# A graph layer on eight cores: a new load phase and a new order of hub work

## The chip, the cores and the metric

One Trainium2 chip, all 8 cores. Each core computes 4 of the 32 samples and exchanges nothing with the others. The metric is device time in microseconds (us) of the slowest core.

## The reference

For each sample `x` (256 x 1024), with `adj` (256 x 256) used as the weight of both layers:

```
h   = max(layernorm(x), 0)
fv  = mean of h over the 256 rows                       # one value per column, 1024
sim = outer(fv, fv) / ||fv||^2
adjacency[i] = the columns ranked 2 to 9 in row i of sim, made symmetric, diagonal 1
gc(x, W, b)  = (adjacency / degree) @ (x @ W.T + b)
out = x + gc(relu(gc(h, adj, b1)), adj, b2)
```

Each row of `sim` is `fv` times a positive number, so all rows name the same columns, except that the first of the ranking drops out. Eight columns (the hubs) are linked to all; every other column is linked to the eight and to itself. The products with the adjacency are therefore sums over eight columns plus the column itself; only the hubs' own columns need the sum over all.

## The kernel before

A core holds its samples n = 0 to 3 in halves k or m = 0, 1 of 128 rows: a tile is (n, k), 128 x 1024. Five engines work in program order, tied by semaphores.

**Load phase.** SyncE issues the adjacency (L326) and the eight tiles of x (L323). VectorE builds an identity, takes row scales of the adjacency (`row_scales`), then for each tile: statistics in two halves (`bn_part` L689) and their join (L694), the reciprocal of the standard deviation that ScalarE took (L702), three Newton steps and a shift (L707 to L722). ScalarE scales the weights (L488), copies their transposes back (L494), and normalises each tile (`h_tile` L513). TensorE runs small warm-up matmuls (`warm` L1089), transposes the weights, and then takes product 1 (`gemm1` L1027): in fp32 for samples 0 and 1, in three fp16 products of high and low parts for samples 2 and 3. One fp32 128x512 matmul of the program is two records in the trace. The fp16 weights come from `w_split` (L380, L383), the high and low parts of h from POOL (`h_high` L411, `h_low` L416), the high ones of sample 3 from VectorE (L782).

**Hubs.** Column sums of h (`colsum` L995) go to VectorE's `rank` (L735 to L748), which finds the hub indices of all samples. ScalarE sets product 1 aside from PSUM to `g_f` (`set_aside` L520). There are three PSUM units, so a product can start only when an earlier one is set aside or output. A `gather` copies the eight hub columns of a sample from `g_f` by registers: ScalarE for sample 0 (L578), POOL for the others (L311). `bias1(n)` (L770, L774) sums them on VectorE. ScalarE then applies relu and bias to the eight (`excess` L543) and to the tiles (`g_tile` L535). `g_high` (L551 on ScalarE, L795 on VectorE) and `g_low` (L802) split g into fp16 parts. POOL's `hub_values` (L423 to L430) and `set_hubs` (L438) compute the hubs' own columns and write them into `g_split` by eight copies.

**Product 2 and output.** `gemm2` (L1051) of sample n waits for `set_hubs(n)`; a sample is 24 matmuls of 128x512, twelve for each half m. VectorE adds `x` plus the second bias (`add_bias2`, L788, two on POOL L445) and product 2 (`output` L811), and SyncE stores. VectorE's order at the end is `bias1(3)`, output (0,0), (0,1), low part (2,0), output (1,0), low part (2,1), output (1,1), low part (3,0), output (2,0), low part (3,1), and the outputs (2,1), (3,0), (3,1).

## Time and profile before

| | |
|---|---|
| time, median of 3 runs | 83.64 us (83.61 to 85.34) |
| the profiled execution | 83.86 us, span of its slowest core 81.9 us |
| spans of the eight cores | 79.6 to 81.9 us |
| busy share of the span | PE 76%, DVE 71%, ACT 55%, POOL 43% |
| idle time of PE ahead of product 2 | 8.7 us, released by POOL's `g_split` L438 |
| granted TensorE clock, core by core | 0.930 to 0.948 |

PE is TensorE's matmuls, DVE VectorE, ACT ScalarE, POOL GpSimd. The clock is the share of full speed that was granted to TensorE. Times in an order of time are us from the start of the span, and a busy time of several instructions in one row reaches from the first start to the last end.

### The profile page before, as it was taken

How to read it: one execution, taken by the hardware profiler on the slowest of the kernel's cores; microseconds unless marked ns; L12 is line 12 of the kernel's file. 1: busy time of each engine (PE TensorE's matmuls, PEld its weight loads, DVE VectorE, ACT ScalarE, POOL GpSimd, SP SyncE). 2: the span in 40 equal slices, each digit the busy share in tenths (PEclk: the TensorE clock that was granted, in tenths of full speed). 3: DMA queues.
4: the chain of work that ended last, by engine and by line, in shares of the span. 5: the costliest groups of instructions: out<-in, count | busy, mean ns of one | idle time of the engine just before them, and what ended most of it. 6: DMA issues, size and time to landing. Idle time of an engine off the chain costs nothing.

```text
span 81.9 us, 1171 instructions; the slowest of 8 cores (79.6 to 81.9 us)
## 1 busy us (share of the span) xinstructions
PE 62.2 (76%) x290; PEld 30.1 (37%) x290; DVE 58.2 (71%) x157; ACT 45.3 (55%) x89; POOL 34.8 (43%) x109
## 2 busy tenths in 40 slices
PE   0299919999999999999959000799999699689700
PEld 0298813444343345644413000233444244134500
DVE  5663799949999899978496897332589977906700
ACT  2514262772779984986999999999960000000000
POOL 4012710018639979934007889984000580410000
PEclk9999995699999999999999996556999999999996
DMA  0769987960000000000000000000335650653470
GB/s 7 138 238 338 324 300 240 286 274 36 0 0 0 8 0 0 0 0 4 0 0 4 0 0 0 0 0 8 156 146 210 256 244 16 256 242 120 161 269 0
DMA packets 3026, 8.77 MB, mean 107 GB/s; under 512 B 324, under 2 KB 840, under 8 KB 3016
## 3 DMA queue, kind: packets, MB, share of 16 engines
q1 hardware_dynamic: 3008, 8.65, 30.1%
q8 instruction: 4, 0.07, 0.3%
q14 instruction: 6, 0.05, 0.2%
q10 hardware_dynamic: 8, 0.00, 0.0%
HBM read 4.46 MB, written 4.19 MB: 106 GB/s over the span
## 4 chain that ended last, share of the span: by engine, by line
PE 26%; DVE 21%; ACT 16%; issue 13%; DMA 8%; POOL 7%; POOLq 3%; SPq 1%; ACTq 0%; DVEq 0%
PE ps_ring L1051 19%; DMA x_sb<-x 8%; PE ps_ring L1027 7%; DVE stats L689 6%; ACT g_f L520 5%; ACT h_f L513 5%; DVE g_split L802 4%; POOL g_split L438 3%; DVE h_split L782 3%; ACT g_f L535 2%; ACT fv L501 2%; DVE h_f L811 2%; POOL u L426 1%; DVE nrm L707 1%; POOL hub_p L311 1%
## 5 line engine op out<-in xcount | busy, mean ns | idle before, releaser
L1051 PE MATMUL ps_ring<-g_split,w_t 128*128 128x512 f16 (+1 forms) x102 | 23.6, 395 | 8.7 <-POOL g_split L438 8.7
L1051 PEld LDWEIGHTS ps_ring<-g_split,w_t 128*128 128x128 f16 x102 | 10.3, 103 | 21.9 <-issue 13.0
L1027 PE MATMUL ps_ring<-h_f,w_t 128*128 128x512 f32 x32 | 16.7, 666 | 2.0 <-ACT h_f L513 2.0
L811 DVE SCALAR_TENSOR_TENSOR h_f<-ps_ring,sc,x_sb 128x512 f32<-128x512 f32 (+1 forms) x17 | 12.0, 717 | 8.0 <-PE ps_ring L1051 7.9
L689 DVE BATCH_NORM_STATS2 stats<-x_sb 128x6 f32<-128x512 f32 x16 | 10.8, 679 | 1.8 <-DMA x_sb<-x 1.8
L438 POOL COPY g_split<-u_split 128x4 f16 x32 | 6.7, 276 | 11.5 <-DVE g_split L802 11.0
L1027 PE MATMUL ps_ring<-h_split,w_t 128*128 128x512 f16 x48 | 10.7, 379 | 0.9 <-ACT g_f L520 0.9
L513 ACT ACTIVATE h_f<-x_sb,nmr,rstd 128x1024 f32<-128x1024 f32 x8 | 9.9, 1239 | 1.6 <-DVE nmr L722 1.3
L802 DVE SCALAR_TENSOR_TENSOR g_split<-g_f,q,g_split 128x1024 f16<-128x1024 f32 x8 | 10.2, 1279 | 0.6 <-ACT g_split L551 0.4
L1027 PEld LDWEIGHTS ps_ring<-h_f,w_t 128*128 128x128 f32 x32 | 6.3, 208 | 9.8 <-issue 9.8
L535 ACT ACTIVATE g_f<-g_f,bq,sc 128x1024 f32<-128x1024 f32 x8 | 9.8, 1234 | 0.0
L416 POOL TENSOR_TENSOR h_split<-h_f,h_split 128x1024 f16<-128x1024 f32 x4 | 8.9, 2227 | 0.8 <-DVE h_split L782 0.6
L520 ACT ACTIVATE g_f<-ps_ring 128x1024 f32<-128x1024 f32 x8 | 7.9, 1009 | 0.0
L1027 PEld LDWEIGHTS ps_ring<-h_split,w_t 128*128 128x128 f16 x48 | 4.6, 99 | 6.5 <-ACT g_f L520 1.3
L311 POOL COPY hub_p<-g_f 128x2 f32 x24 | 3.7, 209 | 7.1 <-ACT g_f L520 5.8
L551 ACT ACTIVATE g_split<-g_f,q 128x1024 f16<-128x1024 f32 x6 | 6.7, 1146 | 0.0
L507 ACT ACTIVATE std<-meanvar,eps_t 128x1 f32<-128x1 f32 x8 | 2.3, 293 | 5.7 <-DVE meanvar L694 5.7
L1089 PE MATMUL ps_ring<-ident 128*128 128x128 f32 x26 | 5.2, 378 | 0.0
L1089 PEld LDWEIGHTS ps_ring<-ident 128*128 128x128 f32 x26 | 4.9, 289 | 0.1
L788 DVE TENSOR_SCALAR x_sb<-x_sb,bias_t 128x1024 f32<-128x1024 f32 x6 | 4.2, 744 | 0.0
L995 PE MATMUL ps_cs<-h_f,onehot 128*32 128x256 f32 x64 | 4.1, 384 | 0.0
L426 POOL TENSOR_SCALAR u<-g_sum,d_sum 128x1 f32<-128x1 f32 x8 | 3.4, 445 | 0.4
(92 smaller groups left out, 60.3 us busy)
## 6 DMA issues: line engine op xcount, KB each, us to landing
x_sb<-x SPq DMA_DIRECT2D x8, 512.0 KB, 11.1
out<-h_f SPq DMA_DIRECT2D x6, 512.0 KB, 2.7
out<-h_f SPq DMA_DIRECT2D x3, 256.0 KB, 2.3
adj_sb<-adj SPq DMA_DIRECT2D x1, 256.0 KB, 3.0
out<-h_f SPq DMA_DIRECT2D x2, 128.0 KB, 2.2
bias_rows<-b ACTq DMA_DIRECT2D x2, 1.0 KB
```

Of the source, the lines that this page charges most:

```text
L416: pool.tensor_tensor(h_split[:, n, 1, k], h_f32[:, n, k], h_split[:, n, 0, k], ALU.subtract).then_inc(s_hlo[n][k], 1)
L438: ins = pool.tensor_copy(g_split[:, n, :, :, bass.ds(v, 1)], u_split[:, n])
L513: nc.scalar.activation(h_f32[:, n, k], x_sb[:, n, k], ACT.Relu, bias=nmr[:, n, k:k + 1], scale=rstd[:, n, k:k + 1], accum_out=h_sum[:, k, ...
L520: nc.scalar.activation(g_f32[:, n, m], unit("gemm1", n, m)[:, :, :].rearrange("p a n -> p (a n)"), ACT.Copy).then_inc(s_aside[n][m], 1)
L535: nc.scalar.activation(g_f32[:, n, m], g_f32[:, n, m], ACT.Relu, bias=bq[:, n, m:m + 1], scale=sc1[:, m, 0:1], accum_out=g_sum[:, n, m:m + ...
L551: nc.scalar.activation(g_split[:, n, 0, m], g_f32[:, n, m], ACT.Identity, bias=q8[:, n, m:m + 1]).then_inc(s_ghi[n][m], 1)
L689: c.mark(V.bn_stats(stats[:, n, k, hf], x_sb[:, n, k, hf * HALF:(hf + 1) * HALF]))
L802: V.scalar_tensor_tensor(g_split[:, n, 1, m], g_f32[:, n, m], q8[:, n, m:m + 1], g_split[:, n, 0, m], ALU.add, ALU.subtract).then_inc(s_gl ...
L811: V.scalar_tensor_tensor(result[:, n, m, cols], place(n, m, cols), sc2[:, m:m + 1], x_sb[:, n, m, cols], ALU.mult, ALU.add).then_inc(s_o[n ...
L1027: ins = MM(unit("gemm1", n, m)[:, hf], w[:, m * P:(m + 1) * P], src[:, hf * HALF:(hf + 1) * HALF], start=k == 0 and z == 0, stop=k == KT - ...
L1051: ins = MM(place(n, m, cols), w[:, m * P:(m + 1) * P], src[:, cols], start=z == 0, stop=z == len(terms) - 1)
L1089: MM(ps_ring[2][:, 0, 0:P], ident[:, :], ident[:, :], start=True, stop=True)
```

## The change

- SyncE issues only x; ScalarE's queue issues the adjacency ahead of the two biases.
- POOL scales the weights (`w_scale`) and takes the Newton steps and the shift of tiles (0,1), (1,0), (1,1), (2,0), (2,1) (`norm`, four dependent instructions each). VectorE keeps those of (0,0), (3,0), (3,1) and all statistics and reciprocals; the row scales are woven into the first tile's steps.
- TensorE: five wide warm-up matmuls (128x512, reading x) take the place of seven small ones; bias and bound transposes move.
- The fp16 high parts of sample 3's h move from VectorE to ScalarE.
- Set-asides (0,0), (0,1), (2,0) move from ScalarE to VectorE.
- `add_bias2`: sample 0 moves from POOL to VectorE, ahead of `bias1(0)`; samples 2 and 3 move from VectorE to the end of ScalarE's work; those of sample 1 stand between low parts.
- `excess` comes behind the `g_tile` of its sample. POOL takes hub values and columns of sample 0 ahead of the gather of sample 2, and the gather of sample 3 ahead of the columns of sample 1.

The diff, cut to its core:

```diff
-        PE_ORDER = (("bias",), ("warm", 6), ("weights",), ("bound_row",), ("warm", 7),
...
+        PE_ORDER = (("warm", 6), ("bias",), ("warm_wide", 4), ("weights",), ("warm_wide", 1),
...
+        NORM_ON_POOL = TILES[1:6]
...
-            sp.dma_start(adj_sb[:, :, :], adj.rearrange("(m p) s -> p m s", p=P)).then_inc(in_adj, 16)
...
+            def w_scale():
+
+                pool.wait_ge(s_wscale, 1)
+                for m in range(KT):
+                    pool.tensor_scalar(w_scaled[:, m], adj_sb[:, m], setup[:, WSC, m:m + 1], None, ALU.mult
+                                       ).then_inc(s_wscaled, 1)
+
+            def norm(n, k):
+
+                y, a, b = (nrm[:, n, z, k:k + 1] for z in range(3))
+                r = rstd[:, n, k:k + 1]
+                pool.wait_ge(s_inv, TURN[n, k] + 1)
+                link(pool.tensor_scalar(a, meanvar[:, n, k, 1:2], EPS, y, ALU.add, ALU.mult))
+                link(pool.tensor_scalar(b, a, y, -0.5 * HS ** -2, ALU.mult, ALU.mult))
+                link(pool.tensor_scalar(r, b, 1.5, y, ALU.add, ALU.mult))
+                pool.tensor_scalar(nmr[:, n, k:k + 1], meanvar[:, n, k, 0:1], r, -1.0, ALU.mult, ALU.mult
+                                   ).then_inc(s_norm[TURN[n, k]], 1)
...
+            w_scale()
             bound()
+            for tile in NORM_ON_POOL:
+                norm(*tile)
             w_split()
             scales()
-            add_bias2(0, 0)
-            add_bias2(0, 1)
...
-            hubs = [None] + [hub_registers(pool, n) for n in range(1, 3)]
+            hubs = [None, hub_registers(pool, 1)]
             gather(pool, pool.tensor_copy, hubs[1], 1)
-            gather(pool, pool.tensor_copy, hubs[2], 2)
             hubs[0] = hub_registers(pool, 0)
+            hubs += [hub_registers(pool, n) for n in (2, 3)]
             hub_values(0)
             set_hubs(0, hubs[0])
-            hubs.append(hub_registers(pool, 3))
+            gather(pool, pool.tensor_copy, hubs[2], 2)
+            hub_values(1)
             gather(pool, pool.tensor_copy, hubs[3], 3)
-            hub_values(1)
             set_hubs(1, hubs[1])
...
+            act.dma_start(adj_sb[:, :, :], adj.rearrange("(m p) s -> p m s", p=P)).then_inc(in_adj, 16)
...
+            def set_aside(n, m):
+
+                dve.wait_ge(s_gemm1, GEMM1_ORDER.index((n, m)) + 1)
+                V.tensor_copy(g_f32[:, n, m], unit("gemm1", n, m)[:, :, :].rearrange("p a n -> p (a n)")
+                              ).then_inc(s_aside[n][m], 1)
...
+            def warm_wide(count):
+
+                pe.wait_ge(x_in[0][0][0], 16)
+                for _ in range(count):
+                    MM(ps_ring[2][:, 0], ident[:, :], x_sb[:, 0, 0, 0:HALF], start=True, stop=True)
```

Three places in the engines' own order. TensorE from its first instruction, before (`ident` alone is the small warm-up, `w_scaled` the weight transposes, `bias_rows` and `setup` the bias and bound transposes, `h_f` product 1 of sample 0):

```order
L1068 MATMUL ps_mv<-ident,bias_rows 128x4
L1089 MATMUL ps_ring<-ident 128x128 x6
L985 MATMUL ps_ring<-ident,w_scaled 128x128 x4
L1058 MATMUL ps_mv<-ident,setup 1x128
L1089 MATMUL ps_ring<-ident 128x128 x7
L1027 MATMUL ps_ring<-h_f,w_t 128x512 x4
L1063 MATMUL ps_mv<-bound_row,ones 128x2
L1027 MATMUL ps_ring<-h_f,w_t 128x512 x4
```

and in the changed kernel:

```order
L1142 MATMUL ps_ring<-ident 128x128 x6
L1121 MATMUL ps_mv<-ident,bias_rows 128x4
L1148 MATMUL ps_ring<-x_sb,ident 128x512 x4
L1038 MATMUL ps_ring<-ident,w_scaled 128x128 x4
L1148 MATMUL ps_ring<-x_sb,ident 128x512
L1080 MATMUL ps_ring<-h_f,w_t 128x512 x4
L1111 MATMUL ps_mv<-ident,setup 1x128
L1080 MATMUL ps_ring<-h_f,w_t 128x512 x4
L1116 MATMUL ps_mv<-bound_row,ones 128x2
```

Wide warm-ups stand on both sides of the weight transposes, and the bound's two steps moved behind halves of product 1. VectorE behind the ranking, before (`flags` ends the ranking's doubts, `x_sb` is `add_bias2`, `hub_sum` and `bq` are `bias1`, `g_split` high and low parts of sample 0):

```order
L759 TENSOR_SCALAR flags<-best,hubs 4x1
L788 TENSOR_SCALAR x_sb<-x_sb,bias_t 128x1024
L770 TENSOR_REDUCE hub_sum<-hub_p 128x2
L774 TENSOR_SCALAR bq<-hub_sum,sc,b1p 128x1 x2
L788 TENSOR_SCALAR x_sb<-x_sb,bias_t 128x1024
L770 TENSOR_REDUCE hub_sum<-hub_p 128x2
L774 TENSOR_SCALAR bq<-hub_sum,sc,b1p 128x1 x2
L795 TENSOR_SCALAR g_split<-g_f,q 128x1024
L802 SCALAR_TENSOR_TENSOR g_split<-g_f,q,g_split 128x1024
```

and now:

```order
L790 TENSOR_SCALAR flags<-best,hubs 4x1
L821 TENSOR_SCALAR x_sb<-x_sb,bias_t 128x1024 x2
L801 TENSOR_REDUCE hub_sum<-hub_p 128x2
L805 TENSOR_SCALAR bq<-hub_sum,sc,b1p 128x1 x2
L814 COPY g_f<-ps_ring 128x1024
L801 TENSOR_REDUCE hub_sum<-hub_p 128x2
L805 TENSOR_SCALAR bq<-hub_sum,sc,b1p 128x1 x2
L828 TENSOR_SCALAR g_split<-g_f,q 128x1024
L835 SCALAR_TENSOR_TENSOR g_split<-g_f,q,g_split 128x1024
```

Two adds stand ahead of the first `bias1`, and a set-aside (`g_f`) between the two. ScalarE behind its gather of sample 0, before (`gt` is `excess`, `g_f<-g_f` a `g_tile`, `g_f<-ps_ring` a set-aside, `g_split` a high part):

```order
L543 ACTIVATE gt,gt_sum<-hub_p,bq,sc 128x8 x2
L535 ACTIVATE g_f,g_sum<-g_f,bq,sc 128x1024 x2
L520 ACTIVATE g_f<-ps_ring 128x1024 x2
L543 ACTIVATE gt,gt_sum<-hub_p,bq,sc 128x8 x2
L535 ACTIVATE g_f,g_sum<-g_f,bq,sc 128x1024
L520 ACTIVATE g_f<-ps_ring 128x1024
L535 ACTIVATE g_f,g_sum<-g_f,bq,sc 128x1024
L551 ACTIVATE g_split<-g_f,q 128x1024
L520 ACTIVATE g_f<-ps_ring 128x1024
L551 ACTIVATE g_split<-g_f,q 128x1024
```

and now:

```order
L553 ACTIVATE g_f,g_sum<-g_f,bq,sc 128x1024 x2
L561 ACTIVATE gt,gt_sum<-hub_p,bq,sc 128x8 x2
L538 ACTIVATE g_f<-ps_ring 128x1024
L553 ACTIVATE g_f,g_sum<-g_f,bq,sc 128x1024
L538 ACTIVATE g_f<-ps_ring 128x1024
L553 ACTIVATE g_f,g_sum<-g_f,bq,sc 128x1024
L561 ACTIVATE gt,gt_sum<-hub_p,bq,sc 128x8 x2
L569 ACTIVATE g_split<-g_f,q 128x1024 x2
L538 ACTIVATE g_f<-ps_ring 128x1024
```

The excess is behind the tiles, one set-aside is gone, and the last set-aside, of (3,1), is behind both high parts of sample 1.

## Rows read from the trace of the kernel before

**Rows 1.** Stages: window, length, busy us (instructions) by engine; clock, DMA share, GB/s.

```profile
12.00:18.00 6.00, 5.93 (x11) 2.60 (x12) 4.52 (x20) 3.55 (x7) 0.00 (x0) 0.72 0.82 278
...
42.00:52.00 10.00, 2.97 (x13) 1.23 (x14) 7.91 (x12) 10.00 (x21) 7.88 (x25) 0.89 0.00 1
52.00:60.00 8.00, 8.00 (x27) 3.08 (x26) 3.28 (x7) 8.00 (x15) 3.70 (x24) 0.70 0.17 68
```

**Rows 2.** Waits, longest first: engine, line, what it waited for; us, times, longest.

```profile
PE ps_ring L1051 <- POOL g_split L438: 8.7, 3, 6.9
```

**Rows 3.** Order of time, TensorE: start, us, line, operands, [idle before].

```profile
3.78 2.93 PE L1089 MATMUL ps_ring<-ident 128*128 128x128 f32 x12
6.70 1.12 PE L985 MATMUL ps_ring<-ident,w_scaled 128*128 128x128 f32 x4
...
7.83 2.26 PE L1089 MATMUL ps_ring<-ident 128*128 128x128 f32 x14
12.07 5.37 PE L1027 MATMUL ps_ring<-h_f,w_t 128*128 128x512 f32 x8 [1.98 <-ACT h_f L513]
...
17.68 3.70 PE L1027 MATMUL ps_ring<-h_f,w_t 128*128 128x512 f32 x8
...
65.57 5.34 PE L1051 MATMUL ps_ring<-g_split,w_t 128*128 128x512 f16 x24 [0.71 <-POOL g_split L438]
```

**Rows 4.** Order of time, VectorE, around the ranking.

```profile
28.13 3.25 DVE L782 CAST h_split<-h_f 128x1024 f16<-128x1024 f32 x2
31.30 0.42 DVE L735 MAX8 best_q<-ps_cs 100x8 f32<-100x256 f32 x1
...
37.17 0.17 DVE L770 TENSOR_REDUCE hub_sum<-hub_p 128x2 f32<-128x16 f32 x1 [0.69 <-ACT hub_p L578]
```

**Rows 5.** Order of time, POOL.

```profile
18.06 0.26 POOL L400 TENSOR_SCALAR sc<-setup 128x2 f32<-128x2 f32 x1 [7.54 <-DVE setup L684]
...
23.77 1.04 POOL L411 CAST h_split<-h_f 128x1024 f16<-128x1024 f32 x1 [1.87 <-ACT h_f L513]
...
30.86 4.59 POOL L416 TENSOR_TENSOR h_split<-h_f,h_split 128x1024 f16<-128x1024 f32 x2 [0.63 <-DVE h_split L782]
...
43.55 1.61 POOL L311 COPY hub_p<-g_f 128x2 f32 x8 [5.75 <-ACT g_f L520]
...
45.61 1.03 POOL L426 TENSOR_SCALAR u<-g_sum,d_sum 128x1 f32<-128x1 f32 x2
...
48.14 3.51 POOL L438 COPY g_split<-u_split 128x4 f16 x8 [0.17 <-POOL u_split L430]
...
54.06 1.05 POOL L438 COPY g_split<-u_split 128x4 f16 x8 [0.18 <-POOL u_split L430]
```

**Rows 6.** Order of time, ScalarE.

```profile
41.08 1.91 ACT L520 ACTIVATE g_f<-ps_ring 128x1024 f32<-128x1024 f32 x2
42.89 0.38 ACT L543 ACTIVATE gt<-hub_p,bq,sc 128x8 f32<-128x8 f32 x1
...
43.64 1.23 ACT L535 ACTIVATE g_f<-g_f,bq,sc 128x1024 f32<-128x1024 f32 x1
...
58.45 2.19 ACT L551 ACTIVATE g_split<-g_f,q 128x1024 f16<-128x1024 f32 x2
```

**Rows 7.** Order of time, VectorE, hub work and outputs.

```profile
42.98 1.28 DVE L802 SCALAR_TENSOR_TENSOR g_split<-g_f,q,g_split 128x1024 f16<-128x1024 f32 x1
...
45.84 2.73 DVE L788 TENSOR_SCALAR x_sb<-x_sb,bias_t 128x1024 f32<-128x1024 f32 x4
...
59.59 0.75 DVE L811 SCALAR_TENSOR_TENSOR h_f<-ps_ring,sc,x_sb 128x512 f32<-128x512 f32 x1 [0.47 <-PE ps_ring L1051]
...
76.20 1.73 DVE L811 SCALAR_TENSOR_TENSOR h_f<-ps_ring,sc,x_sb 128x512 f32<-128x512 f32 x3 [0.61 <-PE ps_ring L1051]
```

**Rows 8.** The chain that ended last, its first transfers: start, us, what.

```profile
0.75 0.44 SPq L326
...
1.24 6.17 DMA x_sb<-x
```

168 lines of the change are left out of this document (97 added, 71 removed), and 4 rows, old and new, of the table PE_ORDER.

## The prediction

> **What bounds the kernel now.** Times are us from the start of the span, of core 4 in the profiled execution (83.86 us, span 81.9; 1.95 lie outside the span). The median of the runs shown is 83.64, so the profiled one is 0.2 slow; the sum below is made on the profiled one and the 0.2 is taken off at the end.
>
> I read the stages first. In 42 to 52 TensorE is busy for 2.97 of 10 us, in 52 to 60 for all 8 but at a granted clock of 0.70 [rows 1]. So there is a hole before the second product, and a slow start behind it. The waits name the hole: product 2 waits 8.7 us for POOL's hub columns, 6.9 of it at once [rows 2]. Then POOL's order of time: its eight gather copies for sample 2 could not start before 43.55, after 5.75 idle, because ScalarE's set-aside of product (2,1) ended only at 43.0 [rows 5, 6]; `hub_values(0)` is queued behind them, and the columns of sample 0 were set at 51.65. Those eight copies took 3.51 us there and 1.05 for the next sample [rows 5]: VectorE was running `g_low(1,0)` and others [rows 7], and the POOL copies end as these do. The low parts of sample 0 were there at 44.26 [rows 7], 7.4 us before the columns. TensorE's first stretch shows the other loss: eight matmul records from 12.07 took 5.37 us, the next eight of the same form 3.70 [rows 3], with a clock of 0.72 in 12 to 18 [rows 1].
>
> From the second set of outputs on, VectorE leads: the last piece of output (0,1) starts at 59.59 and ends at 60.34, and the last write ends at 77.93 [rows 7], 17.6 later, through a row of low parts, outputs, hub columns and products that the change leaves in its order.
>
> **The change part by part.** *(a) Start.* `x(0,0)` landed at 7.41 [rows 8], behind 256 KB of adjacency on the same queue. Now it is issued first. At the least it gains the 0.49 between the two issues [rows 8] (6.9); at the most a third of its 6.17 us, as 256 of the 768 KB no longer lie ahead of it (5.35). I take 6.4, nearer the first. The Trainium skill (DMA: Bandwidth & Descriptors, Issuing engines are not separate DMA queues) says that transfers issued by different engines interleave on the same 16 engines and save only issue time, which speaks against the second queue: by it the landing is 6.9; no row of before shows two large queues at once.
>
> TensorE then does four wide warm-up matmuls (eight records). They can start at 6.9 (six small ones end at 6.71 [rows 3], the bias transpose takes 0.2). A record costs 0.46 at full clock (3.70 / 8) and 0.92 at half. The small ones took 0.24 each at first and 0.16 later [rows 3], so the first wide ones are slow too; I take 0.6 on average: 11.7. Four transposes (1.12 in the row; I take 0.8 behind the wide ones) and a fifth wide one (0.9) give a first product at 13.4, against 12.07. Its operands are ready: statistics 1.5, row maximum 0.7, eight small steps 1.1 put the scales at 9.7, ScalarE's h(0,0) at 11.1, POOL's scaled weights (two quarters of the 1.04 of a 1024-wide cast, with overhead 0.4 each) at 10.5, and the copy back at 13.1. At full clock product one then takes 3.7, not 5.37: 17.1, plus the bound transpose 17.4, where before the next block began at 17.68 [rows 3]. **Gain 0.3**, no more: what the clock gives, the warm-ups mostly eat.
>
> *(b) Newton steps on POOL.* Four dependent steps cost about 0.33 each there (0.26 in the row and the hand-over [rows 5]), 1.3 against 1.0 on VectorE; they lie beside the next tile's statistics. h(0,1) is ready at about 16.7 (VectorE reaches the reciprocal at 13.4, POOL ends at 14.8, ScalarE has the deviation of (1,1) in front until 15.3). TensorE asks for it at 17.4: hidden, by 0.7. Later tiles have more cover, since TensorE needs 3.7 for a sample's products and the column sums besides, VectorE 3.3 for its two tiles. Behind the five tiles on POOL are queued the weight split (2.0, at the cast's rate), the scales (1.7) and the casts of sample 2, which begin at 26.0 rather than 23.77 [rows 5].
>
> *(c) Ranking.* It started at 31.30, held by VectorE's cast of h(3,1), which ended at 31.38 with the first one stretched: 3.25 for two [rows 4] while POOL's 2.14 us subtraction ran. The casts go to ScalarE; the column sums are complete at about 30.5. **Gain 0.8**: hubs at about 34.0 for 34.73.
>
> *(d) Up to the columns of sample 0.* POOL's last subtraction, over at 35.45 before (30.86 plus 4.59 [rows 5]), ends at 36.8 now. Two `add_bias2` of VectorE stand ahead of `bias1(0)`, and like the cast in (c) I let them wait for POOL: 36.8 + 1.4 = 38.2, `bias1(0)` at 38.9; before it began at 37.17 [rows 4] and ended at 37.83. **Loss 1.0**. ScalarE: two `g_tile` at 1.25 [rows 6] end at 41.5; `excess(0)` (0.75, from 42.89 to 43.64 [rows 6]) at 42.2. VectorE: set-aside (2,0), `bias1(1)` 0.6, then 0.7 + 1.2 + 0.7 + 1.2 for high and low parts and 0.2 of hand-overs. The set-aside reads PSUM: bounds are 0.7 (a 1024-wide add in SBUF, 2.73 for four) and 1.5 (two 512-wide outputs at 0.75 [rows 7]); I take 1.25. Low parts at 44.8. The Trainium skill (VectorE: DVE Perf Modes, Why PSUM operands drop a tier) has fp32 with a PSUM operand at one element a cycle, so a figure in the upper half; at 0.7 all of this would be 0.5 earlier. POOL's `hub_values(0)` lies beside the low parts; the eight copies need 1.05 plus 0.3 to start: **columns at 46.1**, for 51.65.
>
> *(e) From there to output (0,1).* What is late next is not TensorE but `bias1(3)`, which stands ahead of output (0,0) on VectorE. ScalarE after 41.5: excess 0.75, set-aside 0.95, g_tile 1.25, set-aside 0.95, g_tile 1.25, excess 0.75, two high parts 2.15, set-aside (3,1) 1.0 [rows 6]: 50.5. POOL gathers sample 3 only then: 0.4 to start, 1.05, and up to 1.3 under `g_low(1,1)`, of which I take 0.8: 52.8; `bias1(3)` 53.5. Four outputs at 0.67 end at **56.2**, for 60.34. The product of sample 0 (24 matmuls, 5.34 for a later sample [rows 3]) is over at 51.4, or 53.1 if the clock is low at first: hidden. The columns of sample 1 follow the gather, at 53.9, earlier than 55.1 (54.06 plus 1.05 [rows 5]).
>
> *(f) To the end.* VectorE's order is as before: 17.6 more, 73.8 for 77.93. **The sum is 4.1 off.** The second product keeps up: columns at 53.9 give (1,0) at 56.6, asked for after `g_low(2,0)` at 57.4. The four adds moved to ScalarE's end start at 61.3 (two more rounds of two tiles, an excess and two high parts, 5.4 each, after 50.5) and the first is done at 62.4; output (2,0) wants it at 62.6. This margin is thin.
>
> Off the 4.1 I take 0.7. TensorE is now idle for two to three microseconds before the columns of samples 0, 1 and 2, where it was busy before; a stretch at half clock as long as the one in 12 to 18 (0.28 of 6 us, doubled: 3.4 us) costs 1.7 on the path, and I charge it with 0.4. The three margins above (0.7, 0.8, 0.2 us) I charge with 0.3. Left is 3.4: 83.86 - 3.4 - 0.2 = **80.2 us**, 4% faster.
>
> **The rivals.** *Rival 1, the clock.* The idle time in (f) puts the products of samples 1, 2 or 3 at half clock. For it: a hole of 1.98 us ahead of 12.07 was followed by 5.37 for 3.70, and the hole ahead of product 2 by a clock of 0.70 [rows 1, 3]. Against it: the hole is shared out now. One such stretch adds 1.7: 81.9. From 6.8 us at half clock on the path the 3.4 are gone; if both last samples run so throughout, their 48 matmuls cost twice 5.34 more, less about 1 of idle time between them: **89.9, slower than before**.
>
> *Rival 2, the start.* If x lands at 6.9 and the wide warm-ups all run at 0.92, they end at 14.3 and the first product starts at 16.0: 2.6 late, less nothing later, since TensorE is dense up to the ranking. 82.8.
>
> *Rival 3, early columns buy little.* The gather of sample 3, not the columns of sample 0, decides (e). If ScalarE's late set-aside is 1.5 later than summed, or POOL's copies are stretched as in 48.14 (3.51 for 1.05 [rows 5]), output (0,1) ends at about 58: 81.9, within 2%.
>
> *Rival 4, the port.* If VectorE's statistics hold back POOL's steps as its adds and low parts did (1.03 for two steps of 0.25 [rows 5]), each Newton step takes up to 0.6. POOL then needs 2.4 per tile, more than VectorE's 1.65, and ends the fifth 3.2 late, and with it the subtractions and adds of (d): 83.4. Against it, the scales from 18.06 on ran at 0.26 under statistics [rows 5].
>
> *Rival 5, clean.* No friction, set-aside at 0.7: 79.1.
>
> **How the numbers follow.** My forecast 0.50, rival 1 with one stretch 0.14 and in its slower form 0.03, rival 2 0.07, rival 3 0.12, rival 4 0.05, rival 5 0.09. The range reaches from the clean case past rivals 1 and 3: 79.0 to 82.3, 0.85 in all, leaving rivals 2 and 4 and the slow form of 1 outside. A measurement of this kernel tells about 2% from no change, that is below 82.0 or above 85.3. Faster are the forecast, rival 5 and two thirds of rivals 1 and 3: 0.76. Within 2% lie the rest of these and most of 2 and 4: 0.19. Slower by over 2%: 0.05, the slow form of 1 and a mishap in 2 or 4.
>
> **What would show it.** First product at 13.4 and its eight records in 3.7; `bias1(0)` at 38.9 behind two adds that wait for POOL; hub columns of samples 0 and 1 at 46.1 and 53.9; output (0,0) starting at 53.5 right behind `bias1(3)`; last write at 73.8 to 74.6. Wrong would be: the ranking later than before, a clock below 1.00 from 56 on, VectorE waiting for ScalarE's adds, or an output (0,0) that waits for TensorE.

## The result and the profile after

The changed kernel takes **85.25 us** (median; 85.19 to 85.39), the kernel before 83.62 beside it. The ratio is 1.0232, with a 95% interval of 1.0172 to 1.0291: slower, where 80.2 us was forecast. Whether it is slower by more than 2% the interval leaves open. In some executions the cores of one die run at a lower granted clock and take some per cent longer; the ratios are made of the undisturbed executions alone, and where half or more of a kernel's were disturbed, its undisturbed times stand beside the median.

| | before | after | forecast |
|---|---|---|---|
| profiled execution, us | 83.86 | 85.29 | |
| its span, us | 81.9 | 83.4 | |
| first product starts | 12.07 | 16.97 | 13.4 |
| ranking starts | 31.30 | 34.00 | 30.5 |
| hub columns of sample 0 set | 51.65 | 49.5 | 46.1 |
| output (0,1) ends | 60.34 | 59.39 | 56.2 |
| last write of an output ends | 77.93 | 79.47 | 73.8 |

The before column is core 4, as in the rows; the after column is core 6, the slowest after the change. The stages are read first, as in [rows 1]: window, length, busy us of PE, PEld, DVE, ACT, POOL, then clock, DMA share and GB/s.

```profile
12.00:18.00 6.00, 6.00 (x15) 2.55 (x15) 1.89 (x6) 0.96 (x3) 1.10 (x5) 1.00 0.89 298
42.00:52.00 10.00, 7.35 (x35) 3.16 (x33) 6.68 (x12) 10.00 (x20) 6.05 (x27) 1.00 0.00 0
52.00:60.00 8.00, 5.89 (x28) 2.56 (x27) 7.08 (x12) 8.00 (x15) 5.24 (x22) 1.00 0.14 54
60.00:70.00 10.00, 6.77 (x27) 2.55 (x26) 6.35 (x8) 7.96 (x12) 3.12 (x13) 0.83 0.42 169
```

The hole in 42 to 52 has closed, from 2.97 busy us to 7.35, and the clock in 52 to 60 is 1.00 instead of 0.70. The hub order did what it says. The new loss is on either side of it: ahead of 17, and in 60 to 70 at a clock of 0.83.

The waits (engine, line, what it waited for; us, times, longest) and the page's DMA issues (KB, us to landing) name the first:

```profile
PE ps_ring L1104 <- POOL g_split L457: 8.8, 4, 3.2
PE ps_mv L1121 <- DMA bias_rows<-b: 3.1, 1, 3.1
```

```profile
adj_sb<-adj ACTq DMA_DIRECT2D x1, 256.0 KB, 7.3
```

Product 2's wait for hub columns is as long in sum as in [rows 2], but in four pieces of at most 3.2. New is a wait of 3.1 us for the biases, 1 KB in two transfers. The adjacency landed 7.3 us after its issue; in the kernel before that took 3.0.

TensorE in order of time, for [rows 3]:

```profile
3.65 2.90 PE L1142 MATMUL ps_ring<-ident 128*128 128x128 f32 x12 [3.65 <-DVE rows_used L666]
9.69 0.26 PE L1121 MATMUL ps_mv<-ident,bias_rows 4*128 4x4 f32 x1 [3.14 <-DMA bias_rows<-b]
9.88 5.96 PE L1148 MATMUL ps_ring<-x_sb,ident 128*128 128x512 f32 x8
15.68 0.60 PE L1038 MATMUL ps_ring<-ident,w_scaled 128*128 128x128 f32 x4
16.11 1.02 PE L1148 MATMUL ps_ring<-x_sb,ident 128*128 128x512 f32 x2
16.97 3.69 PE L1080 MATMUL ps_ring<-h_f,w_t 128*128 128x512 f32 x8
...
49.66 5.34 PE L1104 MATMUL ps_ring<-g_split,w_t 128*128 128x512 f16 x24 [2.65 <-POOL g_split L457]
57.12 5.34 PE L1104 MATMUL ps_ring<-g_split,w_t 128*128 128x512 f16 x24 [2.11 <-POOL g_split L457]
...
65.81 6.94 PE L1104 MATMUL ps_ring<-g_split,w_t 128*128 128x512 f16 x24 [3.23 <-POOL g_split L457]
73.59 5.36 PE L1104 MATMUL ps_ring<-g_split,w_t 128*128 128x512 f16 x30 [0.84 <-POOL g_split L457]
```

Everything up to the first product stands in a row behind the bias transpose at 9.69. The first product itself takes 3.69, on all eight cores, instead of the 5.37 of [rows 3]. But in the kernel before only cores 4 and 7 had the 5.37; the other six took 3.67 already, so on them the wide warm-ups had nothing to win. Later one product of 24 matmuls takes 6.94 for 5.34, behind an idle time of 3.23.

What makes up that idle time shows on POOL and VectorE, in order of time:

```profile
63.34 0.93 POOL L457 COPY g_split<-u_split 128x4 f16 x7 [5.10 <-DVE g_split L835]
64.49 1.17 POOL L457 COPY g_split<-u_split 128x4 f16 x1 [0.21 <-issue]
```

```profile
64.33 1.27 DVE L835 SCALAR_TENSOR_TENSOR g_split<-g_f,q,g_split 128x1024 f16<-128x1024 f32 x1
68.63 0.75 DVE L844 SCALAR_TENSOR_TENSOR h_f<-ps_ring,sc,x_sb 128x512 f32<-128x512 f32 x1 [3.03 <-PE ps_ring L1104]
```

Eight copies set the hub columns of sample 2. Seven run in one piece. Ahead of the eighth stands 0.21 us in which POOL waited for nothing that the profile shows. In that time VectorE's next low part began, at 64.33, and the last copy, 0.20 long elsewhere, took 1.17, until the low part was over. The product started late, and VectorE waited 3.03 for it. How much of that is the copy, and how much the slow product, is taken apart in Experiment 6.

### The profile page after: what moved, and what is told of

It is laid out like the page before. It is cut to its first block, busy times and chain, and to the rows that moved or that the text cites. A ratio compares the mean times of both kernels' runs of the same rounds, so it can differ in the third digit from the quotient of the medians.

```text
span 83.4 us, 1158 instructions; the slowest of 8 cores (78.0 to 83.4 us)
## 1 busy us (share of the span) xinstructions
PE 63.3 (76%) x286; PEld 29.5 (35%) x286; DVE 54.1 (65%) x136; ACT 46.9 (56%) x90; POOL 39.8 (48%) x129
## 4 chain that ended last, share of the span: by engine, by line
PE 41%; DVE 17%; issue 11%; ACT 10%; DMA 9%; POOL 5%; ACTq 1%; POOLq 1%; DVEq 0%
PE ps_ring L1080 15%; PE ps_ring L1104 12%; DMA bias_rows<-b 9%; PE ps_ring L1148 8%; ACT g_f L553 5%; PE ps_cs L1048 5%; DVE h_f L844 4%; DVE g_split L835 4%; POOL g_split L457 4%; DVE x_sb L821 2%; ACT g_f L538 2%; DVE rank_idx L779 2%; ACT gt L561 1%; ACT g_split L569 1%; POOL hub_p L313 1%
## 5 line engine op out<-in xcount | busy, mean ns | idle before, releaser
L1104 PE MATMUL ps_ring<-g_split,w_t 128*128 128x512 f16 (+1 forms) x102 | 23.0, 385 | 8.8 <-POOL g_split L457 8.8
L1104 PEld LDWEIGHTS ps_ring<-g_split,w_t 128*128 128x128 f16 x102 | 10.1, 101 | 21.6 <-issue 12.5
L844 DVE SCALAR_TENSOR_TENSOR h_f<-ps_ring,sc,x_sb 128x512 f32<-128x512 f32 (+1 forms) x17 | 11.6, 713 | 6.6 <-PE ps_ring L1104 6.5
L1080 PE MATMUL ps_ring<-h_f,w_t 128*128 128x512 f32 x32 | 14.9, 605 | 0.0
L457 POOL COPY g_split<-u_split 128x4 f16 x32 | 5.3, 231 | 11.0 <-DVE g_split L835 10.6
L1080 PEld LDWEIGHTS ps_ring<-h_f,w_t 128*128 128x128 f32 x32 | 5.7, 190 | 7.5 <-issue 6.8
L1148 PE MATMUL ps_ring<-x_sb,ident 128*128 128x512 f32 x10 | 7.0, 851 | 0.0
L313 POOL COPY hub_p<-g_f 128x2 f32 x24 | 5.6, 288 | 0.8 <-ACT g_f L538 0.8
L382 POOL TENSOR_SCALAR w_scaled<-adj_sb,setup 128x256 f32<-128x256 f32 x2 | 1.9, 934 | 8.4 <-DVE setup L697 8.4
L1142 PE MATMUL ps_ring<-ident 128*128 128x128 f32 x12 | 2.9, 432 | 3.6 <-DVE rows_used L666 3.6
L538 ACT ACTIVATE g_f<-ps_ring 128x1024 f32<-128x1024 f32 x5 | 5.0, 1013 | 0.0
L390 POOL TENSOR_SCALAR nrm<-meanvar,nrm 128x1 f32<-128x1 f32 x5 | 1.3, 267 | 6.4 <-DVE nrm L732 6.2
```

Source lines behind the costliest of these rows:

```text
L457: ins = pool.tensor_copy(g_split[:, n, :, :, bass.ds(v, 1)], u_split[:, n])
L538: nc.scalar.activation(g_f32[:, n, m], unit("gemm1", n, m)[:, :, :].rearrange("p a n -> p (a n)"), ACT.Copy).then_inc(s_aside[n][m], 1)
L844: V.scalar_tensor_tensor(result[:, n, m, cols], place(n, m, cols), sc2[:, m:m + 1], x_sb[:, n, m, cols], ALU.mult, ALU.add).then_inc(s_o[n ...
L1080: ins = MM(unit("gemm1", n, m)[:, hf], w[:, m * P:(m + 1) * P], src[:, hf * HALF:(hf + 1) * HALF], start=k == 0 and z == 0, stop=k == KT - ...
L1104: ins = MM(place(n, m, cols), w[:, m * P:(m + 1) * P], src[:, cols], start=z == 0, stop=z == len(terms) - 1)
L1148: MM(ps_ring[2][:, 0], ident[:, :], x_sb[:, 0, 0, 0:HALF], start=True, stop=True)
```

## The experiments

The median of the kernel before moved between 83.4 and 84.4 us from one set of runs to the next, so ratios to it stand beside the medians. The changed kernel ran in a set of its own: a step from its 85.25 us is up to 1 us larger by the ratios than by the medians.

### 1 and 2. The two halves apart

`e4_hub_only` is the kernel before with only the hub work's new order. From it come adds, casts and set-asides on their new engines; the load phase is untouched:

```diff
+                if then == TILES[5]:
+                    set_aside(0, 0)
             norm(*LAST)
-            h_high(3, 0)
-            h_high(3, 1)
+            set_aside(0, 1)
             rank()
             doubts()
-            add_bias2(1, 0)
+            add_bias2(0, 0)
+            add_bias2(0, 1)
             bias1(0)
...
```

> The kernel before with the new hub order alone: set-asides (0,0), (0,1), (2,0) on VectorE, high parts of sample 3 on ScalarE, adds moved, excess behind the tiles, POOL's new order of gathers, hub values and columns; the load phase (queues, warm-ups, Newton steps on VectorE, scaled weights on ScalarE) is that of before. If the hub part of the prediction holds and only its start failed: first product at 12.0, columns of sample 0 at about 44.5 to 46 for 51.7, output (0,0) from 52 on, 81.2 us (80.5 to 82.3) for 83.62. If the new hub order itself costs (its gather of sample 3 and the low clock behind the shared-out idle time): 83.5 us or more.

Measured: 80.45 us (79.76 to 81.08), ratio 0.951 (0.939 to 0.964). The hub half of the forecast holds, 0.75 us better than its mark. The first product started at 11.6 to 13.0 on the eight cores, hub columns were there for product 2 at 44.6 to 46.7. What the changed kernel has on top of it costs 4.8 us, or 7% by the ratios. That is the new load phase together with what its added instructions do to POOL's place in its program: 1.4 of it is the held copy (Experiment 6).

`e3_one_queue` is the changed kernel with the adjacency back on SyncE's queue, ahead of x:

```diff
+            sp.dma_start(adj_sb[:, :, :], adj.rearrange("(m p) s -> p m s", p=P)).then_inc(in_adj, 16)
             for n in range(B):
                 load(n)
...
-            act.dma_start(adj_sb[:, :, :], adj.rearrange("(m p) s -> p m s", p=P)).then_inc(in_adj, 16)
             act.dma_start(bias_rows[0:KT, :], b1.rearrange("(m p) -> m p", p=P)).then_inc(in_small, 16)
```

> The changed kernel with the adjacency back on SyncE's queue ahead of x (the biases alone on ScalarE's). Theory A: the biases land before 4, x(0,0) at 6.4 to 7.4 as before, the first product at 14.0, 82.3 us (81.8 to 83.5), within 0.5 of the run with the biases first on two queues: what the second queue was to give is at most its half microsecond. Theory C: clearly faster than the run with the biases first, 81 us or less, since x no longer shares.

Measured: 83.75 us (82.85 to 84.69), ratio 0.994 (0.988 to 1.000). The biases landed at 3.4 to 3.7 instead of 6.7 to 9.8, x(0,0) at 6.6 to 7.9 instead of 4.9 to 6.9, and the first product came at 13.0 to 15.1, for 12.0 to 17.0. The second queue cost 1.5 us net (2.9% by the ratios), although x came earlier by it. The kernel stayed 0.25 us above the expected range; Theory C is out.

### 3 and 4. Biases ahead of the adjacency on the second queue

`e1_bias_first` keeps two queues and moves only the order on ScalarE's; `e2_small_warm` also replaces the five wide warm-ups by seven small ones:

```diff
-            act.dma_start(adj_sb[:, :, :], adj.rearrange("(m p) s -> p m s", p=P)).then_inc(in_adj, 16)
             act.dma_start(bias_rows[0:KT, :], b1.rearrange("(m p) -> m p", p=P)).then_inc(in_small, 16)
             act.dma_start(bias_rows[KT:2 * KT, :], b2.rearrange("(m p) -> m p", p=P)).then_inc(in_small, 16)
+            act.dma_start(adj_sb[:, :, :], adj.rearrange("(m p) s -> p m s", p=P)).then_inc(in_adj, 16)
```

```diff
-        PE_ORDER = (("warm", 6), ("bias",), ("warm_wide", 4), ("weights",), ("warm_wide", 1),
+        PE_ORDER = (("warm", 6), ("bias",), ("weights",), ("warm", 7),
```

> The changed kernel with one edit: ScalarE's queue issues the two biases first and the adjacency behind them. Theory A (the biases, 1 KB each, land only at 9.6 behind 256 KB of adjacency, and TensorE's bias transpose holds the wide warm-ups, the weight transposes and so all of product 1 behind it): the biases land before 4, the wide warm-ups start with x at 6.9 and not at 9.9, the first product starts at 13.5 to 14.5 and not at 16.97; everything behind it moves by as much, so 82.0 us (81.5 to 83.0) for 85.25. Theory B (the five wide warm-ups are the cost, wherever they start, because their clock is low): they take as long or longer, the first product starts at 15.5 or later, and the time is 84 us or more. Theory C (x and the adjacency on two queues slow each other down): no change in when x lands, 6.8, and 85.2 us.

> As the run with the biases first, and the five wide warm-ups taken out again: six small ones, bias transpose, weight transposes, seven small ones, as before the change. Theory A by itself: TensorE waits for the scaled weights, which POOL has at 11.8 (two scalings of 0.93), then transposes and small warm-ups at a low clock: first product at about 16, no better than the changed kernel, 84 to 85 us; with the biases early, the wide warm-ups cost nothing but fill this wait. Theory B: without them the first product starts at 12.5 to 13.5 and the time falls to 81 us.

Measured: 87.79 us (86.39 to 88.03; its one undisturbed execution took 86.39) and 88.25 us (87.15 to 88.83; undisturbed 87.15 to 88.25), ratio 1.054 (1.043 to 1.064). All expected times for them were lower. My first theory fell. The biases did land at 3.7 to 5.7, but the adjacency, issued two small transfers later, was now the late one:

```profile
adj_sb<-adj ACTq DMA_DIRECT2D x1, 256.0 KB, 10.5
```

The row scales and the weights wait for it, and the first product came at 14.7 to 18.2, with small warm-ups at 17.3 to 19.1. x, at 3.9 to 6.8, had gone ahead of it on the shared engines. The late biases were one symptom of what is wrong with the second queue, and curing it alone moves the lateness to something more important.

### 5. Each part of the load phase alone, on the hub version

In this order: `e6_hub_two_queues`, the adjacency first on ScalarE's queue; `e7_hub_wide`, four and one wide warm-ups; `e8_hub_newton_pool`, the Newton steps of five tiles on POOL.

```diff
-            sp.dma_start(adj_sb[:, :, :], adj.rearrange("(m p) s -> p m s", p=P)).then_inc(in_adj, 16)
...
+            act.dma_start(adj_sb[:, :, :], adj.rearrange("(m p) s -> p m s", p=P)).then_inc(in_adj, 16)
             act.dma_start(bias_rows[0:KT, :], b1.rearrange("(m p) -> m p", p=P)).then_inc(in_small, 16)
```

```diff
-        PE_ORDER = (("bias",), ("warm", 6), ("weights",), ("bound_row",), ("warm", 7),
+        PE_ORDER = (("bias",), ("warm", 6), ("warm_wide", 4), ("weights",), ("bound_row",), ("warm_wide", 1),
```

```diff
             bound()
+            for tile in NORM_ON_POOL:
+                norm(*tile)
             w_split()
...
-                newton_a(*tile)
+                here = tile not in NORM_ON_POOL
+                if here:
+                    newton_a(*tile)
```

> The version with only the new hub order (80.45 us before), with one edit: the adjacency goes out first on ScalarE's queue instead of first on SyncE's. Theory 'two queues starve the small ones' (the adjacency shares the 16 engines with x and lands at 6 to 8 us instead of 3.5 to 4.3, the biases behind it at 7 to 10): everything of TensorE's start that stands behind the bias transpose and the row scales comes 3 to 4 us late, x(0,0) 0.5 to 1.5 us early, the first product at 14.5 to 16.5 instead of 11.6 to 13.0: 82.5 to 84.5 us. Rival 'the order of TensorE is at fault, not the queues' (only with the wide warm-ups behind the bias transpose do the late biases matter): 80 to 81.2 us.

> The version with only the new hub order (80.45 us), with the four and one wide warm-up matmuls of the new load phase in place of the seven small ones; queues, Newton steps and scaled weights as before. The ten records start when x(0,0) lands (6.6 to 8.0 us) and took 7 us in the runs with them. Theory 'wide warm-ups cost' : the first product moves from 11.6 to 13.0 to 13.3 to 15.0 us, and what its faster clock gives back (3.70 instead of 5.37 us, on the cores that had the slow one) leaves 0 to 1.5 us of loss: 80.5 to 82. Rival 'the wide ones are paid back in full or more': 79.5 to 80.4.

> The version with only the new hub order (80.45 us), with the Newton steps of tiles (0,1) to (2,1) on POOL as in the new load phase, and nothing else of it. My prediction had this hidden (about 0): 80.0 to 80.9 us. Rival 'it is part of what the load phase costs' (POOL's weight split, scales and casts of sample 2 queued behind the steps end 2 us later, the subtraction of (3,1) with them, and the two adds of VectorE behind it wait): bias sums of sample 0 1.5 to 2 us later, 81.5 to 82.5. A third way: 20 more instructions in POOL's program move the 0.2 us gap into another group of copies, and those are held under VectorE's low part: 1.2 us more.

Measured for `e6_hub_two_queues`: 84.68 us (84.14 to 85.02), ratio 1.018 (1.011 to 1.024), 4.2 us on top of 80.45 for one moved transfer, 6.7% by the ratios. The first product came at 14.3 to 17.5, as late as expected or later. Its TensorE, core 1, and the first wait of VectorE:

```profile
9.62 0.24 PE L1075 MATMUL ps_mv<-ident,bias_rows 4*128 4x4 f32 x1 [9.62 <-DMA bias_rows<-b]
9.79 2.93 PE L1096 MATMUL ps_ring<-ident 128*128 128x128 f32 x12
...
17.42 2.81 PE L1034 MATMUL ps_ring<-h_f,w_t 128*128 128x512 f32 x6 [1.51 <-ACT h_f L504]
```

```profile
9.90 0.16 DVE L658 COPY bias_t<-ps_mv 128x4 f32<-128x4 f32 x1 [6.38 <-PE ps_mv L1075]
```

Here the biases hold two engines, since VectorE copies them before it touches x. The small warm-ups have nothing wide behind them, so the rival (only the wide ones make the late biases matter) is out.

`e7_hub_wide`: 84.84 us (83.44 to 86.12; undisturbed 83.44 to 83.81), ratio 1.005 (0.999 to 1.011). The first product came at 15.1 to 17.7, later than either way had it. The expectation missed an order: in this version ScalarE copies the weights back ahead of h(0,0), and with the transposes behind the wide warm-ups, h(0,0) waits for both. The run shows that the wide ones at this place cost about 3 us there (5% by the ratios), not what they cost alone.

`e8_hub_newton_pool`: 80.66 us (79.31 to 80.87), of which one execution, 79.31, was undisturbed. In the whole time no difference to 80.45 is shown. Core by core there is one. Its VectorE on core 2:

```profile
28.69 0.43 DVE L754 MAX8 best_q<-ps_cs 100x8 f32<-100x256 f32 x1 [2.80 <-PE ps_cs L1021]
...
33.16 4.02 DVE L809 TENSOR_SCALAR x_sb<-x_sb,bias_t 128x1024 f32<-128x1024 f32 x2
```

The ranking is 0.8 us earlier than on the same core of `e4_hub_only`, with the same first product (11.6 and 11.7), but POOL's subtractions end later, and the two adds of VectorE, 0.75 each elsewhere, end with them. `bias1(0)` begins at 37.10 for 35.97 there, and output (0,1) ends 43.6 after the first product for 42.5. So the Newton steps are not hidden when the first product is on time: they cost 1.1 us up to the outputs. 0.3 of it comes back at the end, where the rest takes 17.2 for 17.5. The third way of the expectation came out in part: the gap did move, to behind the eighth copy of sample 2, where it holds none of them.

### 6. The held copy

Twelve, then 20, one-column memsets on POOL ahead of the hub copies of sample 2, where it idles 5 us:

```diff
             hub_values(2)
+            idle_fill(20)
             set_hubs(2, hubs[2])
```

> The changed kernel with twelve one-column memsets on POOL behind its hub values of sample 2, where POOL idles 5 us anyway. In the changed kernel the eighth copy of sample 2's hub columns started 0.21 us after the seventh with nothing to wait for, and so fell under VectorE's low part of (3,0): it ended 1.2 us late, and the product behind it ran at half clock. Theory 'place in POOL's program' (the 0.21 us is POOL fetching instructions at a fixed place in its program; the change moved the place into these copies): the memsets move it away, the eight copies take 1.05 us in one piece, the columns of sample 2 come 1.2 us earlier and the low-clock stretch in 65 to 69 goes or loses its effect: 82.3 to 84.0 us for 85.25. Rival 'just late' (the columns race VectorE's low part whatever POOL's program looks like): the last copy is held again, 85.2 us, or later.

> The changed kernel with 20 memsets instead of 12 behind POOL's hub values of sample 2. Twelve moved the 0.21 us gap from behind the seventh to behind the first of the eight hub copies of sample 2, two memsets for one copy, and seven copies were then held under VectorE's low part instead of one: 85.6 us. Two cores escaped (the low part began 0.4 us later there), and their last write came 59.9 us behind their first product instead of 62.7. Theory 'place in POOL's program costs 1.2 us and then a low clock': 20 memsets put the gap ahead of the first copy, in idle time; all eight copies take 1.05 us in one piece, the last write comes about 60 us behind the first product, 82.3 to 83.5 us for 85.25. Rival 'the clock falls there anyway, and the held copies lie beside it': 84.8 to 85.6.

Twelve: 85.6 us, ratio 1.029 (1.024 to 1.034). The gap moved from behind the seventh copy to behind the first, and seven were held. POOL of core 6:

```profile
58.67 0.41 POOL L454 MEMSET pad_t<- 128x1 f32 x12
63.72 0.20 POOL L462 COPY g_split<-u_split 128x4 f16 x1 [4.63 <-DVE g_split L841]
64.15 2.13 POOL L462 COPY g_split<-u_split 128x4 f16 x7 [0.23 <-issue]
```

So one copy stands for two memsets in POOL's program, and 20 memsets, worth ten copies, move the gap ahead of all eight. Twenty: 83.84 us (82.87 to 84.31), ratio 0.994 (0.990 to 0.998), 1.4 us less than the changed kernel (2.9% by the ratios), and a little above the expected 82.3 to 83.5. POOL and TensorE of core 5, the slowest:

```profile
57.78 0.64 POOL L454 MEMSET pad_t<- 128x1 f32 x20
62.84 1.05 POOL L462 COPY g_split<-u_split 128x4 f16 x8 [4.42 <-DVE g_split L841]
```

```profile
49.14 6.88 PE L1110 MATMUL ps_ring<-g_split,w_t 128*128 128x512 f16 x24 [2.62 <-POOL g_split L462]
...
64.03 5.34 PE L1110 MATMUL ps_ring<-g_split,w_t 128*128 128x512 f16 x24 [1.96 <-POOL g_split L462]
```

The eight copies are one piece, the idle time ahead of the product is 1.96 for 3.23, and the product took 5.34 for 6.94. Twenty useless instructions made the kernel faster.

The last of these numbers is not the memsets' doing. On this core the stretch at half clock lies in the product of sample 0, at 49.14, ahead of the memsets at 57.78. Two other kernels of the list below have the held copy and the slow product each without the other. TensorE and POOL, `e12_one_queue_fill20` on core 0 (eight copies in one piece, slow product), then `e10_one_queue_small` on core 0 (copy held, product at full speed):

```profile
61.86 7.03 PE L1110 MATMUL ps_ring<-g_split,w_t 128*128 128x512 f16 x24 [1.96 <-POOL g_split L463]
60.67 1.05 POOL L463 COPY g_split<-u_split 128x4 f16 x8 [4.42 <-DVE g_split L841]
```

```profile
64.98 5.34 PE L1104 MATMUL ps_ring<-g_split,w_t 128*128 128x512 f16 x24 [3.23 <-POOL g_split L458]
63.66 1.18 POOL L458 COPY g_split<-u_split 128x4 f16 x1 [0.21 <-issue]
```

From the end of output (0,1) to the last write it took, in us:

| | product of sample 2 in 5.34 | in 6.8 to 7.03 |
|---|---|---|
| copies in one piece | 17.2 (this run, core 5) | 18.9 (`e12`, core 0) |
| last copy held | 18.5 (`e10`, core 0) | 20.2 (changed kernel, core 5) |

The held copy costs 1.3, the slow product 1.7, and the two simply add. In the changed kernel seven of eight cores have both. Every core of it has at least one such slow product; in that of sample 0 or 1 it is nearly hidden. Which one it falls on, these runs don't explain: in `e6_hub_two_queues` all cores idle 2.1, 1.9 and 1.96 us ahead of the three products, four have the product of sample 2 slow, and the other four have none.

In the run with twelve, two cores escaped by luck. On core 1 the product of sample 1 ran at half clock and VectorE waited 0.41 us for it, so its low part began at 64.03, behind the copies, and the product of sample 2 ran at full speed: last write 59.9 us after the first product, for 62.8 on core 6. That is both losses at once. A TensorE that was slow one product earlier made that core 2.9 us faster.

That the gap sits at a fixed place of POOL's program is shown, and it was there before the change, among the copies of sample 3, where no low part follows:

```profile
71.22 0.68 POOL L438 COPY g_split<-u_split 128x4 f16 x5 [0.22 <-issue]
```

That it is POOL reading its next instructions is inferred. In 64 to 66 of the changed kernel one instruction transfer of 0.01 MB is on record:

```profile
q14 instruction: 1, 0.01, 1.9%
```

The Trainium skill (Advanced Engine Details and Errata, ISA Cache) has an instruction cache of two lines per engine, so a crossing at fixed places fits. The transfer moves with the gap: with 20 memsets it is in 58 to 60, and 64 to 66 has none. It starts behind the gap (65.2 in the changed kernel), so it is not what POOL waited for, and no run names the engine that it serves.

### 7. What the wide warm-ups are worth with one queue

`e10_one_queue_small` is `e3_one_queue` with small warm-ups, `e11_one_queue_small_fill20` adds the 20 memsets. Their diffs are the one of TensorE's order in `e2_small_warm` and the one of Experiment 6.

> The changed kernel with the adjacency back on SyncE's queue ahead of x (83.75 us) and, in addition, the five wide warm-up matmuls replaced by seven small ones behind the weight transposes. Newton steps, scaled weights and row scales stay as in the new load phase. Theory 'the wide warm-ups delay the first product by what they take' (8 records in 6.4 us there, in which the weight transposes and the product wait): first product at 11.8 to 13.3 instead of 13.0 to 15.1; 81.0 to 82.6 us. Rival 'without them the first product runs at half clock and gives all of it back': 83.2 to 84.

> The one before with the 20 memsets behind POOL's hub values of sample 2. If both theories hold the two add up: 79.3 to 81.0 us, level with the version that has only the new hub order (80.45) or ahead of it. If only the warm-ups matter, it is equal to the one before within 0.3 us.

Measured: 86.25 us, ratio 1.022 (1.015 to 1.029), and 84.55, ratio 1.007 (1.002 to 1.013). Both expectations of the first missed: without the wide ones it is 2.5 us slower, with the first product at 15.5 to 16.9 for 13.0 to 15.1. The memsets took 1.7 off again, and both times expected of the second missed with the first. TensorE of the first, core 1:

```profile
6.47 0.26 PE L1121 MATMUL ps_mv<-ident,bias_rows 4*128 4x4 f32 x1
12.97 1.12 PE L1038 MATMUL ps_ring<-ident,w_scaled 128*128 128x128 f32 x4 [6.24 <-POOL w_scaled L383]
13.88 3.19 PE L1142 MATMUL ps_ring<-ident 128*128 128x128 f32 x14
16.87 4.66 PE L1080 MATMUL ps_ring<-h_f,w_t 128*128 128x512 f32 x8
```

Now TensorE idles 6.24 us for the scaled weights, and the transposes, 14 small records and part of the product run slow. POOL's row for them is the long one, behind VectorE's row scales, which stand among the steps of x(0,0):

```profile
11.07 1.85 POOL L383 TENSOR_SCALAR w_scaled<-adj_sb,setup 128x256 f32<-128x256 f32 x2 [9.52 <-DVE setup L697]
```

In the kernel before, the weights were transposed at 6.70 [rows 3], before x had landed. The new load phase has put them behind x, though the adjacency is there at 3.5 to 4.3.

### 8. Putting it together

`e12_one_queue_fill20` undoes both losses. `e13_weights_first` also takes the weights out from behind x, scales them on ScalarE again, and drops the fifth wide warm-up. `e14_bias_behind_wide` is the changed kernel with the bias transpose behind the four wide warm-ups. `e15_hub_three_wide` is `e4_hub_only` with three wide ones, behind the transposes, for the seven small ones. The diffs, of `e13_weights_first` (TensorE's order, ScalarE, VectorE), `e14_bias_behind_wide` and `e15_hub_three_wide` (TensorE's order):

```diff
-        PE_ORDER = (("warm", 6), ("bias",), ("warm_wide", 4), ("weights",), ("warm_wide", 1),
+        PE_ORDER = (("warm", 6), ("bias",), ("weights",), ("warm_wide", 4),
...
+            weights_scaled()
+            weights_back()
             std_dev(0, 0)
             h_tile(0, 0)
-            weights_back()
...
             identity()
+            row_max()
+            row_floor()
+            row_power()
+            row_inverse()
+            row_scale()
             bn(0, 0)
-            row_max()
             inverse_std(0, 0)
-            row_floor()
...
```

```diff
-        PE_ORDER = (("warm", 6), ("bias",), ("warm_wide", 4), ("weights",), ("warm_wide", 1),
+        PE_ORDER = (("warm", 6), ("warm_wide", 4), ("bias",), ("weights",), ("warm_wide", 1),
```

```diff
-        PE_ORDER = (("bias",), ("warm", 6), ("weights",), ("bound_row",), ("warm", 7),
+        PE_ORDER = (("bias",), ("warm", 6), ("weights",), ("bound_row",), ("warm_wide", 3),
```

> The changed kernel with the adjacency back on SyncE's queue (83.75 us alone) and the 20 memsets that move the 0.21 us gap out of the hub copies (1.4 us off the changed kernel). Theory 'two independent losses': they add up, 82.0 to 82.6 us. What is then left to the version with only the new hub order (80.45) is the first product, at 13.0 to 15.1 there for 11.6 to 13.0. Rival 'they overlap': 83.3 us or more.

> The one before (adjacency on SyncE's queue, 20 memsets), with the scaled weights taken out from behind x: row maximum and row scales on VectorE ahead of the statistics of x(0,0), the scaling back on ScalarE with the copy back right behind it, the weight transposes ahead of four wide warm-ups. Theory 'the weights stand in series behind x' (row scales done at 10.5, POOL's scaling 1.85 us more, transposes, a wide warm-up and the copy back: 14.8): with them done by 8 us the first product waits only for h(0,0) and the wide warm-ups, 12.0 to 13.6 instead of 13.0 to 15.1, 80.0 to 81.5 us. Rival 'the wide warm-ups alone hold it' (8 records, 5.2 to 7.7 us behind x): first product no more than 0.7 us earlier, 81.5 to 82.5.

> The changed kernel with one edit: the bias transpose stands behind the four wide warm-ups instead of ahead of them; the two queues stay. Theory 'the late biases hold TensorE's queue' (they landed at 6.7 to 9.8 with x at 4.8 to 7.2, and the wide warm-ups behind them started 0.2 us after the biases): the wide ones start at 6.7 to 7.3 on every core, the first product comes at 12.0 to 15.5 instead of 12.0 to 17.0: 83.0 to 84.5 us for 85.25. Rival 'the adjacency is as late as the biases, and the scaled weights hold the first product anyway' : 84.8 to 85.5.

> A version meant to beat both: only the new hub order (80.45 us), with three wide warm-up matmuls behind the weight transposes in place of the seven small ones. They start when x(0,0) lands and take 4 to 5 us, about what h(0,0) needs. Theory 'clean clock at no cost': the first product stays at 11.6 to 13.0, and its low-clock stretch (5.3 us for 3.7 on three cores of eight) is gone: 79.5 to 80.3 us. Rival 'the slowest core is set elsewhere': 80.2 to 80.8. Rival 'the wide ones end late on cores with a slow start': 81 to 82.

| kernel | us | ratio (interval) | first product, 8 cores |
|---|---|---|---|
| changed | 85.25 | 1.023 (1.017 to 1.029) | 12.0 to 17.0 |
| e14, bias behind wide | 83.25 | 0.989 (0.985 to 0.992) | 11.6 to 15.0 |
| e12, one queue, 20 memsets | 82.04 | 0.971 (0.966 to 0.977) | 13.3 to 14.8 |
| e13, and weights first | 80.80 | 0.960 (0.956 to 0.964) | 11.4 to 12.8 |
| e4, hub order only | 80.45 | 0.951 (0.939 to 0.964) | 11.6 to 13.0 |
| e15, and three wide | 79.97 | 0.952 (0.947 to 0.957) | 11.5 to 12.5 |

The first four lines take the loss apart, and all four kernels came out in their expected ranges. The queue (1.5) and the held copy (1.4) add up, to 3.2; by the ratios it is 2.9% each and 5.2% together. The weights in series, with the fifth wide warm-up that went out with them (0.9 of TensorE's time at full speed), are 1.2 more. The late biases alone are 2.0; they are part of what the second queue costs, not beside it. In `e13_weights_first`, core 2, the same eight wide records take 3.70 and end ahead of h(0,0):

```profile
7.14 0.67 PE L1044 MATMUL ps_ring<-ident,w_scaled 128*128 128x128 f32 x4 [0.38 <-ACT w_scaled L500]
7.73 3.70 PE L1154 MATMUL ps_ring<-x_sb,ident 128*128 128x512 f32 x8
12.35 3.67 PE L1086 MATMUL ps_ring<-h_f,w_t 128*128 128x512 f32 x8 [0.92 <-ACT h_f L525]
```

The first product then waits for its operand, as before the change, and not for TensorE. With that the load phase is down to what it was, and no better. `e15_hub_three_wide` has no slow first product on any core (3.67 on the slowest; four cores of `e4_hub_only` took 5.3), yet the ratio is that of `e4_hub_only`: its expected gain is not shown, and its first rival, a slowest core that is set elsewhere, is not out. Two of its cores have the slow product of sample 2. Both beat the two kernels of the case by 4 to 5%; which of them is faster these runs don't tell.

## Why the prediction missed

Point by point, in times of core 6 after the change:

- **(a), the start: failed, by 3.6 us of the 5.** "They can start at 6.9" had the wide warm-ups wait for x alone. They stand behind the bias transpose, and I had it take "0.2" without asking when 1 KB on the second queue, behind 256 KB, lands: a wait put at nothing. It landed 3.1 us after TensorE asked; they began at 9.88, 3.0 late. The eight records took 5.96 for my 4.8, 1.2 more; from there to the first product it was 1.13 for 1.7, 0.6 less. Together 3.6. I had weighed a rule on the second queue, but only for x. By the Trainium skill (DMA: Bandwidth & Descriptors, Issuing engines are not separate DMA queues) transfers from different engines interleave on the same 16, and another queue only saves issue time. The trace agrees as to the sharing, 3.0 to 7.3 us for the same 256 KB. The landing of x(0,0) bears out neither my 6.4 nor the 6.9 that I had worked out for the rule: 6.79 on core 6, but 4.9 to 6.9 over the eight cores, where the kernel before had 6.4 to 7.6.
- **The clock in (a)** was worth 1.7 only on the two cores of eight whose first product had been slow. The forecast took it for all.
- **The same step, a second time.** "POOL's scaled weights (... 0.4 each)" were 0.93 each, and the scales under `e3_one_queue` were done at 10.4, not 9.7. In the changed kernel the late biases cover that; `e13_weights_first` shows it costs 1.2 us once they don't. The price was read from a 1024-wide cast, another operation.
- **(b), Newton steps: held in the changed kernel, by the lateness of its first product.** They are 0.26 each at a pitch of 0.37 for my 0.33, and TensorE does not wait for h(0,1). In `e8_hub_newton_pool`, where the first product is on time, output (0,1) is 1.1 later behind it; (d) had charged 1.0 for what POOL has queued behind the steps.
- **(c) to (e), ranking and hubs: held, relative to the first product.** The ranking came 17.0 after it, for 17.1; bias1(0) waited for the two adds behind POOL; the set-aside took 1.21 for 1.25. Output (0,1) ended 42.4 after it for 42.8. `e4_hub_only`, at 80.45 us, is the direct test.
- **(f), to the end: failed, by 2.5 us.** "VectorE's order is as before: 17.6 more" was 20.1. The order is as before, but two terms are missing. One I had not got: the gap in POOL, which holds a hub copy under VectorE's low part, 1.3. The other is Rival 1's single stretch at half clock, in the product of sample 2: 1.6 on core 6, where I had charged 0.4 and given it a chance of 0.14. The gap did not cause it, nor it the gap; without either the rest takes 17.2.
- The 0.7 us of friction that I had charged is to be taken off again: 80.2 + 3.6 + 2.5 - 0.4 - 0.7 = 85.2.
- **Rival 2** was nearest, a first product at 16.0 for 16.97, but not by its mechanism. x landed at 6.8 on this core, as it assumed, yet the records waited for the biases until 9.88, and they were slow for only part of the time (5.96 for its 7.4). The 0.07 I gave it was too little, as the start had two unknown queues and one unseen operation in it.

## What to carry over

When a transfer moves to another queue, follow every transfer that shares the engines with it, the smallest too, and ask which engine has its wait at the head of its order: 1 KB of biases held TensorE for 3.1 us, and putting them first only made the adjacency the late one (87.79 us, and 86.39 at the least). Work that can be over before the big input lands (here the weights, at 6.70) must not be put in series behind it, however well the interleaving reads. And when a short group of copies races another engine's long operation by 0.1 us, the margin is no margin: test it by moving the group, since any instruction added ahead can decide it.
